# Expert products summed by accumulating DMAs in a metaformer block with a routed mixture of experts

**Trace summary.** The page is one execution under the profiler, slowest core; times in us unless marked ns, Lnnn a source line. Parts: engine busy times, 40 slices in busy tenths (PEclk is TensorE's granted clock), DMA queues, the critical chain, the costliest instruction groups (busy, mean ns, idle before and its releaser), DMA issues.

```text
span 428.2 us, 10938 instructions; the slowest of 8 cores (425.3 to 428.2 us)
## 1 busy us (share of the span) xinstructions
PE 398.4 (93%) x2729; PEld 262.5 (61%) x2729; DVE 386.0 (90%) x1499; ACT 339.3 (79%) x1074; POOL 359.7 (84%) x572
## 2 busy tenths in 40 slices
PE   5998798799999999999999999999999999989982
PEld 4676576667766666666666666666665655544420
DVE  4369779999999999999999999999989999888877
ACT  3366755578889898888888889888888877977983
POOL 6457634749999899999998999998889888989984
PEclk9999989999999999999999999999999999999998
DMA  5522201000011111111111011000000000010011
GB/s 166 92 65 66 58 15 48 25 2 28 26 49 52 49 51 52 51 50 51 51 51 43 10 51 51 26 26 27 25 28 27 26 26 27 25 52 25 26 50 49
DMA packets 11185, 18.40 MB, mean 43 GB/s; under 512 B 1267, under 2 KB 3059, under 8 KB 11124
## 3 DMA queue, kind: packets, MB, share of 16 engines
q1 hardware_dynamic: 10980, 17.51, 13.4%
q10 hardware_dynamic: 144, 0.20, 0.2%
HBM read 9.31 MB, written 8.39 MB: 41 GB/s over the span
## 4 chain that ended last, share of the span: by engine, by line
PE 68%; DVE 11%; ACT 7%; issue 7%; POOL 6%; DVEq 0%; ACTq 0%; POOLq 0%
PE pq L466 10%; PE px L512 10%; PE px L514 9%; PE px L513 9%; PE t L378 8%; PE t L429 5%; DVE acc L1054 4%; ACT prod L654 3%; PE t L384 3%; POOL xn L753 2%; DVE st L903 1%; PE pk L415 1%; PE px L466 1%; PE pq L401 1%; PE pq L403 1%
## 5 line engine op out<-in xcount | busy, mean ns | idle before, releaser
L654 ACT ACTIVATE prod<-px,gate 128x128 f32<-128x128 f32 x512 | 148.6, 395 | 13.8 <-PE px L514 12.7
L1054 DVE SCALAR_TENSOR_TENSOR acc<-px,gate,acc 128x128 f32<-128x128 f32 x312 | 107.2, 343 | 1.8
L512 PE MATMUL px<-we_h,x2h 128*128 128x512 f16 x256 | 96.9, 379 | 5.4 <-DVE acc L1054 3.0
L514 PE MATMUL px<-we_h,x2l 128*128 128x512 f16 x256 | 97.0, 379 | 0.0
L513 PE MATMUL px<-we_l,x2h 128*128 128x512 f16 x256 | 97.0, 379 | 0.0
L805 POOL TENSOR_TENSOR prod<-prod 128x1280 f32<-128x1280 f32 (+1 forms) x31 | 86.2, 2780 | 4.7 <-ACT prod L654 4.7
L753 POOL TENSOR_SCALAR xn<-xa,nmean,rs 128x128 f32<-128x128 f32 x128 | 55.4, 448 | 20.9 <-ACT rs L608 20.9
L770 POOL TENSOR_SCALAR xn<-x,nmean,rs 128x128 f32<-128x128 f32 x128 | 55.4, 447 | 0.2 <-ACT rs L608 0.2
L466 PE MATMUL pq<-mix,qt 128*128 128x256 f32 x224 | 54.3, 385 | 0.0
L813 POOL TENSOR_TENSOR prod<-prod 128x640 f32<-128x640 f32 (+1 forms) x31 | 46.0, 1483 | 0.1
L1054 DVE SCALAR_TENSOR_TENSOR acc<-px,gate,x 128x128 f32<-128x128 f32 x104 | 36.1, 347 | 10.5 <-PE px L514 9.9
(11 more groups left out here) (169 smaller groups left out, 971.5 us busy)
## 6 DMA issues: line engine op xcount, KB each, us to landing
xa<-in_x SPq DMA_DIRECT2D x32, 256.0 KB, 2.7
out<-acc SPq DMA_DIRECT2D x31, 256.0 KB, 2.0
prod<-in_L_ffn_expert_w SPq DMA_DIRECT2D x1, 512.0 KB
out<-acc SPq DMA_DIRECT2D x2, 128.0 KB, 1.7
wq<-in_L_conv_w_qkv ACTq DMA_DIRECT2D x1, 192.0 KB, 3.6
wo<-in_L_conv_w_out SPq DMA_DIRECT2D x1, 64.0 KB, 4.6
bo<-in_L_conv_b_out SPq DMA_DIRECT2D x1, 64.0 KB, 6.1
ln_s<-in_L_conv_ln_scale SPq DMA_DIRECT2D x1, 64.0 KB, 9.3
```

The lines of the kernel that those rows point to most:

```text
L512: mm(bank, hi, we_h[:, w], start=True, stop=False)
L514: mm(bank, lo, we_h[:, w], start=False, stop=True).then_inc(S["exps" if half else "expv"], 1)
L654: last = af(prod[:, m % 2, e, tile_of(t)], unit_bank(m, 2 * t + 1)[:, e * P:(e + 1) * P], ACT.Copy, scale=gate[:, m % 2, t, HALF + e:HALF ...
L1054: v.scalar_tensor_tensor(out=a, in0=unit_bank(m, 2 * t)[:, e * P:(e + 1) * P], scalar=gate[:, m % 2, t, e:e + 1], in1=x2[:, m % X2, tile_o ...
```

**Old kernel.**

| what | value |
|---|---|
| time, median of 3 (lowest to highest) | 429.11 us (428.85 to 430.66) |
| profiled execution, its own time / span of its slowest core | 429.99 us / 428.2 us |
| busy: PE, DVE, ACT, POOL | 398.4, 386.0, 339.3, 359.7 us |
| busy in 250 to 310 us: PE, DVE, ACT, POOL | 59.96, 57.72, 53.67, 56.32 of 60 us |
| busy in 360 to 400 us: PE, DVE, ACT, POOL | 36.42, 35.30, 33.59, 36.83 of 40 us |
| DMA, mean share of the 16 engines in 250 to 310 us | 0.08 |
| GpSimd's other large steps, mean of one | `qn` 1047 ns; `xn1` 448 ns a tile; `xn2` 447 ns a tile |

**Reference program.**

```python
x = x + _L0_conv_ref(_ln_c(x), w_qkv, w_out, b_out, ln_scale)      # linear attention over the 4096 tokens of an image
t = _to_tokens(x)
t = t + _L0_ffn_ref(_ln_t(t), router_w, router_b, expert_w, expert_b)

def _L0_ffn_ref(x, router_w, router_b, expert_w, expert_b):
    router_probs = softmax(x @ router_w + router_b)
    top_p, top_i = top_k(router_probs, 2)
    top_p = top_p / sum(top_p)
    expert_out = einsum('bnd,edc->bnec', x, expert_w) + expert_b   # 8 experts, 128 x 128 each
    gathered = take_along_axis(expert_out, top_i[..., None], axis=2)
    return einsum('bnk,bnkc->bnc', top_p, gathered)
```

**Change tried.** For blocks 0 to 29 the three additions of GpSimd become DMAs that it issues and that add their source to what lies at their destination, SBUF to SBUF: products 2 and 3 onto 0 and 1 (128 x 1280 or 1024 elements, 640 or 512 KB), then 1 onto 0 (half of that), then the sum onto `acc` (256 KB). `sum_last` stays on GpSimd. Each step waits for the DMA before it. ScalarE's `prod` gets a third buffer, and waits for the output sum of three blocks back where it waited for that of two. GpSimd's orders in the last three phases are new. Block 30 is summed by GpSimd and block 31 by VectorE as before, with their semaphores counted from 30.

```diff
-        pool=("qn prepare xn1 xn2 gb pairs gc ysum gate sum3 y gap"),              # main
+        pool=("pairs qn prepare xn1 xn2 ysum gb gc gate gap sum3 y"),
-        pool=("qn xn2 pairs gb ysum gc sum3 prepare gate y gap"),                  # drain
+        pool=("pairs qn xn2 ysum gb gc gate prepare gap sum3 y"),
-        pool=("xn2 pairs prepare gb ysum gc sum3 gate y gap"),                     # tail
+        pool=("pairs xn2 ysum gb prepare gc gate gap sum3 y"),
...
-        prod = sb("prod", [P, 2, HALF, (T + 1) * P])
+        prod = sb("prod", [P, PR, HALF, (T + 1) * P])                              # PR = 3
...
+        def summed_by_dma(m):
+            return m < SUMMED_BY_DMA                                               # 30
+
+        def wait_y(eng, m):
+
+            if m < 0:
+                return
+            if summed_by_dma(m):
+                eng.wait_ge(y_in[m % 2], 16 * (m // 2 + 1))
+            else:
+                eng.wait_ge(S["y"], m - SUMMED_BY_DMA + 1)
...
                 if t == 0:
-                    at_least(act, S["y"], m - 1)
+                    wait_y(act, m - PR)
...
                 pool.wait_ge(S["prod"], m * T + T)
                 at_least(pool, S["prod3"], sum3_before(m + 1))
+                if summed_by_dma(m):
+                    gp.dma_start(prod[:, r, 0:2, groups], prod[:, r, 2:4, groups], accum_op=ALU.add).then_inc(pairs_in, 16)
+                    return
                 gp.tensor_tensor(prod[:, r, 0:2, groups], prod[:, r, 0:2, groups], prod[:, r, 2:4, groups], ALU.add).then_inc(S["pairs"], 1)
...
-                pool.wait_ge(S["pairs"], m + 1)
+                if summed_by_dma(m):
+                    pool.wait_ge(pairs_in, 16 * (m + 1))
+                    gp.dma_start(prod[:, r, 0, groups], prod[:, r, 1, groups], accum_op=ALU.add).then_inc(ysum_in, 16)
+                    return
+                pool.wait_ge(S["pairs"], m - SUMMED_BY_DMA + 1)
...
                 pool.wait_ge(S["acc"], accs_before(m + 1))
                 at_least(pool, S["sum3"], sum3_before(m + 1))
-                pool.wait_ge(S["ysum"], m + 1)
-                gp.tensor_tensor(acc[:, m % 4, :], acc[:, m % 4, :], prod[:, m % 2, 0, 0:T * P], ALU.add).then_inc(S["y"], 1)
+                if summed_by_dma(m):
+                    pool.wait_ge(ysum_in, 16 * (m + 1))
+                    at_least(pool, y_in[m % 2], 16 * (m // 2))
+                    gp.dma_start(acc[:, m % 4, :], prod[:, m % PR, 0, 0:T * P], accum_op=ALU.add).then_inc(y_in[m % 2], 16)
+                    return
+                pool.wait_ge(S["ysum"], m - SUMMED_BY_DMA + 1)
+                gp.tensor_tensor(acc[:, m % 4, :], acc[:, m % 4, :], prod[:, m % PR, 0, 0:T * P], ALU.add).then_inc(S["y"], 1)
```

More of the change, by code:

```diff
@@ L38 @@
 EARLY_O, EARLY_K, EARLY_C, EARLY_P = 4, 10, 7, 7
+SUMMED_BY_DMA = 30
+PR = 3
 WARM_UP = 8
@@ L266, in metaformer_kernel @@
         y_out = [sem(f"s_y_out{r}") for r in range(4)]
+        pairs_in, ysum_in = sem("s_pairs_in"), sem("s_ysum_in")
+        y_in = [sem(f"s_y_in{r}") for r in range(2)]
         block = ctx.enter_context(nc.Block())
@@ L344, in _ @@
                 if 0 <= m < M:
-                    sp.wait_ge(S["y"], m + 1)
+                    wait_y(sp, m)
                     if m < M - 1:
@@ L349, in _ @@
                         sp.dma_start(out_v[m][:, half_of(0)], acc[:, m % 4, half_of(0)]).then_inc(y_out[m % 4], 16)
-                        sp.wait_ge(S["y"], M + 1)
+                        wait_y(sp, M)
                         sp.dma_start(out_v[m][:, half_of(1)], acc[:, m % 4, half_of(1)]).then_inc(y_out[m % 4], 16)
@@ L650, in products @@
                 if t == 0:
-                    at_least(act, S["y"], m - 1)
+                    wait_y(act, m - PR)
                 act.wait_ge(S["exps"], m * T + t + 1)
                 for e in range(HALF):
-                    last = af(prod[:, m % 2, e, tile_of(t)], unit_bank(m, 2 * t + 1)[:, e * P:(e + 1) * P], ACT.Copy,
+                    last = af(prod[:, m % PR, e, tile_of(t)], unit_bank(m, 2 * t + 1)[:, e * P:(e + 1) * P], ACT.Copy,
                               scale=gate[:, m % 2, t, HALF + e:HALF + e + 1])
@@ L662, in products_last @@
                     act.wait_ge(S["expv"], m * T + T)
-                    at_least(act, S["y"], m - 1)
+                    wait_y(act, m - PR)
                     for e in range(HALF):
-                        last = af(prod[:, m % 2, e, tile_of(T)], unit_bank(m, 2 * T - 2)[:, e * P:(e + 1) * P], ACT.Copy,
+                        last = af(prod[:, m % PR, e, tile_of(T)], unit_bank(m, 2 * T - 2)[:, e * P:(e + 1) * P], ACT.Copy,
                                   scale=gate[:, m % 2, T - 1, e:e + 1])
@@ L801, in sum_pairs @@
                     return
-                r, groups = m % 2, slice(0, (T + 1 if m not in FOUR_ON_DVE else T) * P)
+                r, groups = m % PR, slice(0, (T + 1 if m not in FOUR_ON_DVE else T) * P)
                 pool.wait_ge(S["prod"], m * T + T)
                 at_least(pool, S["prod3"], sum3_before(m + 1))
+                if summed_by_dma(m):
+                    gp.dma_start(prod[:, r, 0:2, groups], prod[:, r, 2:4, groups], accum_op=ALU.add).then_inc(pairs_in, 16)
+                    return
                 gp.tensor_tensor(prod[:, r, 0:2, groups], prod[:, r, 0:2, groups], prod[:, r, 2:4, groups], ALU.add).then_inc(S["pairs"], 1)
@@ L817, in sum_last @@
                 if m not in FOUR_ON_DVE:
-                    pool.wait_ge(S["ysum"], m + 1)
+                    if summed_by_dma(m):
+                        pool.wait_ge(ysum_in, 16 * (m + 1))
+                    else:
+                        pool.wait_ge(S["ysum"], m - SUMMED_BY_DMA + 1)
                     at_least(pool, y_out[m % 4], 16 * (m // 4))
-                    gp.tensor_tensor(acc[:, m % 4, tile_of(T - 1)], prod[:, m % 2, 0, tile_of(T)], x2[:, m % X2, tile_of(T - 1)], ALU.add)\
+                    gp.tensor_tensor(acc[:, m % 4, tile_of(T - 1)], prod[:, m % PR, 0, tile_of(T)], x2[:, m % X2, tile_of(T - 1)], ALU.add)\
                         .then_inc(S["sum3"], 1)
@@ L1061, in finish @@
                     return
-                r, groups = m % 2, half_of(h)
+                r, groups, done = m % PR, half_of(h), M - 1 - SUMMED_BY_DMA + h
                 dve.wait_ge(S["prod"], m * T + (h + 1) * T // 2)
-                dve.wait_ge(S["pairs"], m + h)
+                dve.wait_ge(S["pairs"], done)
                 v.tensor_tensor(prod[:, r, 0:2, groups], prod[:, r, 0:2, groups], prod[:, r, 2:4, groups], ALU.add).then_inc(S["pairs"], 1)
-                dve.wait_ge(S["pairs"], m + h + 1)
-                dve.wait_ge(S["ysum"], m + h)
+                dve.wait_ge(S["pairs"], done + 1)
+                dve.wait_ge(S["ysum"], done)
                 v.tensor_tensor(prod[:, r, 0, groups], prod[:, r, 0, groups], prod[:, r, 1, groups], ALU.add).then_inc(S["ysum"], 1)
-                dve.wait_ge(S["ysum"], m + h + 1)
+                dve.wait_ge(S["ysum"], done + 1)
                 dve.wait_ge(S["acc"], accs_before(m) + (h + 1) * (T // 2) * HALF)
-                dve.wait_ge(S["y"], m + h)
+                dve.wait_ge(S["y"], done)
                 v.tensor_tensor(acc[:, m % 4, groups], acc[:, m % 4, groups], prod[:, r, 0, groups], ALU.add).then_inc(S["y"], 1)
```

**Forecast.** TensorE was taken to bound the main phase; GpSimd's list with DMA waits would add 0 to 1.5 us times 20 slots there and 1 to 2 us times 12 after, likeliest +15 us: 444 us, range 420 to 500.

**Outcome.** New time over old: 1.3593, so slower.

The kernel takes 584.07 us (583.86 to 585.07) where it took 429.88 us in the same measurement: 1.3593 times as long, 95% interval 1.355 to 1.3635. The profiled execution has a span of 582.4 us; every core lies between 579.9 and 582.4 us. Some executions are slower, with a lower granted clock on the cores of one die (one of the run with the summing one slot later took 528.01 us); where a ratio is given, it leaves them out. First the page of the changed kernel: busy times, granted clock, some of the costliest groups and the DMA issues.

What follows compares the result with a forecast made beforehand.

Steps and rivals of the forecast that it cites:

- the waits for landings: In GpSimd's list: the second DMA waits for the first, `sum3` and the third for the second; only partly covered by other work.
- GpSimd's list takes, in series, 11 to 13 us a slot: GpSimd, each slot: about 1 + 5.5 + 1 + 4 + 0.5 + 1 = 13 us at worst, 11 us at best.
- 0 to 1.5 us over a slot: Main phase: GpSimd's list with its DMA waits exceeds the slot by this much, times 20 slots.
- +15 us: Whole kernel: the likeliest sum of the time added in main phase, drain and tail.
- The times of the DMAs: GpSimd's DMAs: 5 to 6 us for the first, 3.5 to 4.5 for the second, about 1 us for each issue.
- That TensorE bounds the main phase: Main phase: TensorE, busy 59.96 of 60 us, fills the 11.53 us slot, so relieving GpSimd cannot shorten it.
- 12 to 24 for the drain and tail: Drain and tail: less work covers the waits, so 1 to 2 us over a slot, times 12.

**Why the prediction had the direction right and the size wrong.**

The prediction said slower, 444 us, with a range to 500; the kernel took 584.07 us against 429.88. The direction owes something to luck: the waits for landings that it forecast are there, but they are off the path of the changed kernel, and a wait that it left out made the time.

- **The main cause.** The change puts the step that issues the first addition (`pairs`) at the head of GpSimd's list, ahead of the softmaxed queries. This step waits for ScalarE's last products of the slot before, which wait for TensorE's last experts, and TensorE's list begins with the queries. So the engines run in series: 0.56 us of issue, 1.43 of queries, 12.92 of TensorE, 1.93 until ScalarE's products are there and noticed, 16.84 us a slot where the kernel before took 11.60 on average. With the new order and no DMA at all the kernel took 661.69 us, part of it at a lower granted clock (0.71 against 0.90 from 250 to 310 us); with only `pairs` put back behind the queries and the normalising, still without DMAs, it took 457.07. With full DMAs and the order of the change, and only the summing moved to one slot later, so that `pairs` finds its products done, it took 519.66; with the router's step (`gap`) moved behind the output sum as well, so that less stands between the router and the queries, 483.12. These two moves gave back 64 and 37 of the 154 us. Going back to the former order under full DMAs gave only 27 (557.03 us), because there little stands between an issue and the wait for its landing.
- **The step that failed: that GpSimd's list takes, in series, 11 to 13 us a slot.** The prediction's sum took GpSimd's list as if it began when the slot begins and waited only for DMAs. It left out that its first name waits for another engine, and that TensorE waits for what stands behind that name. The trace of before had the order that was given up: `qn` 0.15 us behind `gap`, `pairs` 4.6 us later. "0 to 1.5 us over a slot" in the main phase was 5.65 us (17.25 against 11.60). The sum has a smaller slip too: with 5 to 6 us for the first DMA and 3.5 to 4.5 for the second its terms come to 12 to 14 us, and +15 us lies near the bottom of what its two phases add up to (12 to 54).
- **The times of the DMAs were sized nearly right.** 5 to 6 us for the first was 6.3, 3.5 to 4.5 for the second 3.7; about 1 us an issue, which no row of the kernel before could show, was a record of 0.86 to 0.89 in a slot of the main phase, and the next step starts 0.56 to 0.62 us after it began. The Trainium skill, page "DMA: Bandwidth & Descriptors", section "Anatomy of one DMA", fits 2.0 us plus bytes over 436 GB/s for a DMA issued by GpSimd, by which 640 KB would be an estimated 3.5 us and 320 KB 2.8. The accumulating ones of this trace took 6.3 and 3.7, and the measurement decides.
- **These times are the second limit, not the one that was measured.** With each DMA of the changed kernel cut to its first 128 columns, so that the landings fell to 3.2, 2.7 and 2.4 us, the cores that were granted 0.886 to 0.894 of their clock took 583.4 to 589.9 us, against 579.9 to 582.4 at 0.885 to 0.900 with full ones. Only when the two moves above have shortened the loops do the landings set the slot of the main phase: 6.94 us from the first issue to the second, 3.71 until the second DMA has landed, and 0.99 each for the fourth tile's sum and the last issue, 12.63 us, inside the 11 to 13 us that were forecast, and 483.12 us in all. In the former order, where little hides them, a slot was 15.98 us and the time 557.03.
- **That TensorE bounds the main phase was right of the kernel before, and not of the changed one.** GpSimd's busy time fell from 359.7 to 281.9 us, and no slot became shorter; whether the relief alone could gain anything there stays open, as no run had it without new waits. TensorE gave up its place: it idles 3.93 us a slot until the queries come, and starts again slower, its 512-column matmuls 0.43 us apart (310.13 to 310.56) where they are 0.22 apart before the pause. That is the lower of its two clock levels, 1.2 GHz (granted clock 0.51 from 309.22 to 312.23 us, 1.00 from there to 322.10), and the start of its list, from the queries to the matmul behind the second transposes, took 3.01 us (309.22 to 312.23) against 1.55 before (282.87 to 284.42). The 3.93 us of idle time and the 1.46 us of slower clock are 5.4 us together; this slot is 5.3 us longer than one of 11.53 in the kernel before. The Trainium skill, page "TensorE: Matmul & The Clock Gate", Part 1, says that "the default state is throttled, and activity releases the throttle"; the trace agrees, with 0.43 us behind the pause and 0.22 again from 312.23 on.
- **Of the 154 us,** 96 came in the seventeen slots from block 0's to block 17's `pairs`, and 58 in the stretch after. The prediction had 30 us at most for the main phase and 12 to 24 for the drain and tail. The loop through ScalarE's products belongs to the first stretch: the summing one slot later brought the 96 us down to 32 (229.4 us for the seventeen slots against 197.3), but the 58 only to 53. Moving the router's step as well brought them to 13.5 and 34; some 5 us of either time are the later start of the sums. What the remaining 34 us of the drain and tail consist of was not separated; GpSimd waits 36.9 us there for first DMAs to land.

**What to carry to other kernels.**

When work moves from an engine's arithmetic to DMAs that this engine issues, cost the order of its list as well as the landings: write down for each name what it waits for and who waits behind it, and look for a loop through the heads and tails of the lists. In a software pipeline a step that waits for the end of another engine's slot can be made harmless by giving it one more slot of lag; here that was worth 64 of 154 us, and moving the router's step out of the way of the queries 37. Two DMAs that wait for each other within one slot of an in-order list set a floor by the sum of their landings, whatever the engine saves: here 6.94 + 3.71 us of a slot of 12.63. Giving each of them a slot of its own was not tried.

**What the runs showed of the hardware.**

- In the changed kernel an accumulating DMA within SBUF lands 3.3 us after its issue for 256 KB, 3.7 for 320 KB, 5.3 for 512 KB and 6.3 for 640 KB (medians); the plain 256 KB store to HBM beside them takes 2.2. With only the first 128 columns they take 2.4 to 2.7 us for 64 KB and 3.2 for 128 KB.
- A plain transfer took longer where it was issued into an accumulating one. In the changed kernel the store is issued at the same time as the 640 KB DMA of the next block (307.22 and 307.23 us) and lands after a median of 2.2 us. With the summing one slot later and the router's step moved, it is issued 2.07 us behind that DMA (304.11 and 302.04), and the median is 4.4 us. The 256 KB loads took 4.6 us there, 3.1 in the changed kernel and 2.7 before.
- The record of an issue by GpSimd is 0.86 us long, but the next step starts 0.56 us after it began. The records of the steps behind are longer too (`qn` 1347 ns on average against 1047), yet the starts keep their distance: `qn` to `xn1` 1.04 us (307.79 to 308.83) after, 1.03 us (280.51 to 281.54) before. So the longer means are no slowdown by DMA traffic; the distance of starts is what to read.
- TensorE's waits cost twice here: with the new order and no DMAs it was busy 43.6 of the 60 us from 250 to 310 us and granted 0.71 of its clock, in the kernel before 1.00, and the cores differed by 23 us (632.1 to 655.1 us) as their mean clock did (0.866 to 0.785). Not every wait did: with the summing one slot later alone it was busy 51.4 of the same 60 us, and the granted clock was 1.00.
